# Self-attention passes 2 to 5 as a loop of two turns, and fewer waits in front of scores and weighted values

## The chip, the cores and the metric

The kernel is one program for one core of a Trainium2 chip. TensorE (PE), VectorE (DVE), ScalarE (ACT), GpSimd (POOL) and SyncE (SP, which only issues DMAs here) each run their own list of instructions and wait for each other through semaphores. The metric is the time of one execution on the device in microseconds (us): 799.34 us before the change, the median of 3 runs (797.63 to 799.75). A profiled execution took 798.88 us; its records span 797.2 us, so 1.68 us lie outside the span.

## The reference

One decoder layer in float32 over 32 sequences of 64 tokens and 512 features. What is computed:

```python
def reference(x, ctx_4096, ...):
    x = x + _L0_attn_ref(_layernorm(x), Wq, bq, Wk, bk, Wv, bv, Wo, bo)      # causal, 32 heads of 16
    x = x + _L0_xattn_ref(_layernorm(x), ctx_4096, ...)                       # windows of 16 positions, 8 heads
    x = x + _L0_ffn_ref(_layernorm(x), ...)                                   # shared FFN + 2-of-8 routed FFN, layernorm
    return x

def _L0_attn_ref(x, Wq, bq, Wk, bk, Wv, bv, Wo, bo):
    q = (x @ Wq.T + bq).reshape(b, l, h, hd).transpose(0, 2, 1, 3)            # k, v likewise
    scores = jnp.einsum('bhqd,bhkd->bhqk', q, k) / math.sqrt(hd)
    scores = jnp.where(causal, scores, -jnp.inf)
    out = jnp.einsum('bhqk,bhkd->bhqd', jax.nn.softmax(scores, axis=-1), v)
    return out.transpose(0, 2, 1, 3).reshape(b, l, d) @ Wo.T + bo
```

Only the first of the three parts, the self-attention, is changed, and of the second the place where its constants are made.

## The kernel before

The self-attention runs in eight passes (`DUOS` = 8), numbered d = 0 to 7. A pass takes 256 tokens (four sequences), in two halves p = 0 and 1 of 128 tokens. Every matrix product with a weight is split in three (`split3`, line 119: high by high, low by high, high by low). On TensorE one pass goes through these steps (the loop `for d in range(DUOS)` in `tensor`):

1. `scores(d, 0)`: 16 matmuls that write the causal mask into the four score banks (line 615), then the matmuls of keys and queries (line 623).
2. `out_projection(d-1, 1)` of the pass before, `values(d, 0)`, and K of the next pass (`transposed(d + 1, "K", c)`), with the transposes of the probabilities (`prob_transposes`, line 634) between them.
3. `attend(d, 0)`: the weighted values (line 648), then `scores(d, 1)`.
4. `transposed(d + 1, "Q", 0)`, `out_projection(d, 0)`, `values(d, 1)`, the rest of Q of the next pass, `prob_transposes(d, 1, r)`.
5. `attend(d, 1)` and `x_transposes(d + 2, p)` (line 579), the transposed input of the pass after the next.

The PSUM banks that these steps fill are shared by a table of units (`work`: X0, X1, K0 to K3, Q0 to Q3, V0, V1, P00 to P13, O0, O1, Y0, Y1), with four pairs of semaphores, `a_work_full0` to `3` and `a_work_freed0` to `3`. `wait_free` waits until a unit's bank is empty, `wait_read(unit, m)` until the reader of this unit in pass m has done. Since units share semaphores, the value waited for is a count over all the units in front. `score_freed[r]` says that VectorE has read score bank r.

ScalarE takes the K, Q, probability and attention results out of PSUM (`a_kT` is K; line 360 writes the transposed probabilities to `a_stage`). VectorE does the softmax sums and the layernorm. POOL scales the probabilities (line 294), adds the bias row to the residual (line 290) and, in passes 1, 2, 3 and 5, also makes a part of the constants that the window attention needs (`window.constants`, parts 0 to 3). SP issues three kinds of DMA per pass near each other: the next input `a_xin` (512 KB, line 246), the finished rows from `a_yo` (line 237) and the residual `a_xres` (line 239).

All eight passes are straight code: each engine's list has every pass written out. The window attention (14 of its 16 steps) and the expert part use loops already (`steps`, line 90): a register holds the step, and a wait on a count is done with a register computed for it. TensorE's compiled program has 12,037 instructions (a matmul is a weight load and a multiply; 770,368 bytes, 64 each); the body of its window loop has 999 of them and one pass of the self-attention 943.

Of the kernel before, what the change touches and what calls it, by code (L numbers as in the profile page):

```python
# [40 lines left out]
class Banks:  # L41
# [38 lines left out]
    def freed_sem(self, unit):  # L80
        return self.freed[self.at[unit]]

# [56 lines left out]
def attention_phase(nc, ctx, sems, psum, consts, x, wqT, bq, wkT, bk, wvT, bv, woT, bo, y, out, spare):  # L139
# [68 lines left out]

    def sync(sp, window):
# [47 lines left out]
    def gpsimd(pool, window):  # L257
# [52 lines left out]
        for d in range(DUOS):  # L310
            if d > 0:
                bias_residual(d, 0)
            for r in range(4):
                normalise(d, 0, r)
            if d + 2 < DUOS:
                rstd_of(d + 2)
            if d == DUOS - 2:
                window.add_norm(0)
            if d == DUOS - 1:
                window.add_norm(1)  # L320
                window.spread_keys(0)
# [3 lines left out]
            if d in (1, 2, 3, 5):  # L325
                window.constants({1: 0, 2: 1, 3: 2, 5: 3}[d])

    def scalar(act, window):
        def x_hi(m, p):
            work.wait_full(act, f"X{p}", m)  # L330
            act.activation(xT[m % 2][0][:, :, p * P:(p + 1) * P], work.tile(f"X{p}")[:].rearrange("p (k t) -> p k t", k=KC),
# [7 lines left out]
        def k_out(m, c):  # L339
            work.wait_full(act, f"K{c}", m)  # L340
            for e in range(2):
                ins = act.activation(kT[m % 2][:, c, e, :], work.tile(f"K{c}")[:, 0:2 * P], ACT.Identity,  # L342
# [12 lines left out]
        def probT_out(m, p, r):  # L355
            u = f"P{p}{r}"
            work.wait_full(act, u, m)
            if m == 0:
                act.wait_ge(w_lo, 4)
# [10 lines left out]
        for p in range(2):  # L370
            x_hi(0, p)
# [8 lines left out]
        for c in range(4):  # L380
            k_out(0, c)
# [4 lines left out]
        for p in range(2):  # L386
            x_hi(1, p)
# [3 lines left out]
        for d in range(DUOS):  # L391
            more = d < DUOS - 1
# [5 lines left out]
            if more:  # L398
                for c in range(2):
                    k_out(d + 1, c)  # L400
            for r in range(2):
                probT_out(d, 0, r)
            if more:
                k_out(d + 1, 2)
            for r in range(2, 4):
                probT_out(d, 0, r)
            if more:
                k_out(d + 1, 3)
# [13 lines left out]
            if d + 2 < DUOS:  # L422
                for p in range(2):
                    x_hi(d + 2, p)
            if d == DUOS - 2:
                window.scale_biases()
        window.weights_high()
        window.rows_high(1)

    def vector(dve, window):  # L430
# [16 lines left out]
        def x_lo(m, p):  # L447
            wait(dve, xhi_ready, 2 * m + p + 1)
            dve.tensor_tensor(xT[m % 2][1][:, :, p * P:(p + 1) * P],
                              work.tile(f"X{p}")[:].rearrange("p (k t) -> p k t", k=KC), xT[m % 2][0][:, :, p * P:(p + 1) * P].bitcast(F32), ALU.subtract)\  # L450
# [52 lines left out]
        for p in range(2):  # L503
            x_lo(0, p)
# [9 lines left out]
        for p in range(2):  # L514
            x_lo(1, p)
# [11 lines left out]
        def softmax(m, p, done):  # L527
# [3 lines left out]
            if done >= 0:  # L531
# [5 lines left out]
        for d in range(DUOS):  # L537
            more, two = d < DUOS - 1, d + 2 < DUOS
# [9 lines left out]
            if d == DUOS - 2:  # L548
# [9 lines left out]
            if d == DUOS - 2:  # L558
# [8 lines left out]
            if two:  # L567
                for p in range(2):
                    x_lo(d + 2, p)
# [3 lines left out]
    def tensor(pe, window):  # L573
        def x_transposes(m, p):
# [3 lines left out]
            for c in range(KC):  # L578
# [1344 lines left out]
```

## Time and profile before

| | |
|---|---|
| median of 3 runs | 799.34 us (797.63 to 799.75) |
| profiled execution, its own time | 798.88 us |
| its span | 797.2 us |
| PE busy | 758.4 us, 95% of the span |
| DVE, ACT, POOL busy | 66%, 55%, 44% |
| instruction packets of queue q8 | 47, 0.77 MB |

The profile gives, for each engine, busy time and idle time, and for each idle stretch what ended it. `<-ACT a_stage L360` after an idle time means that the engine waited for ScalarE's instruction on line 360, which writes `a_stage`. `<-issue` means that no other engine and no DMA that the profile shows was waited for: the engine itself had not issued the instruction. PEclk, or the last but two column of a table by stretch, is the clock that TensorE was granted, as a share of full speed. One pass of the self-attention takes some 33 us, the whole phase somewhat over a third of the span. The instructions themselves are fetched from memory by DMA: the queue of TensorE's is q8, with one packet of 16 KB, that is 256 instructions, each.

### The profile page before, as it was taken

The page shows a single profiled execution, that of the slowest core. Times are in us where ns is not written, and L with a number is a line of the kernel's source. Part 1 is how long each engine was busy: PE and PEld are TensorE (multiplying, and loading weights), DVE is VectorE, ACT ScalarE, POOL GpSimd, SP SyncE. Part 2 cuts the span into 40 slices and gives each one's busy share as a digit, 9 for nine tenths or more (in the row PEclk, how much of TensorE's full clock was granted, in tenths as well). Part 3 has the DMA queues.
Part 4 walks back from the last instruction along what each step waited for, and adds up shares of the span by engine and source line. Part 5 has one row for each costly group of instructions (what it writes and reads, how often), then busy time and mean ns, then how long its engine had stood idle before and what let it go on. Part 6 is the DMA issues. An engine that isn't in the chain of part 4 may idle for free.

```text
span 797.2 us, 30741 instructions
## 1 busy us (share of the span) xinstructions
PE 758.4 (95%) x13009; PEld 652.3 (82%) x13009; DVE 522.4 (66%) x1104; ACT 437.7 (55%) x918; POOL 351.8 (44%) x398
## 2 busy tenths in 40 slices
PE   8899998999999887999999999999999999999995
PEld 8788887888888666888788888767799899898894
DVE  5778886777787787787777777743646346345342
ACT  6645454554545447999998889876242232232230
POOL 3523343442344344466445444415554354363362
PEclk9999999999999999999999999999999999999998
DMA  8110202023110112262322324305021021020110
GB/s 285 59 56 28 68 14 81 2 82 112 41 54 28 42 49 63 97 219 66 115 82 66 120 77 159 94 30 198 1 80 55 24 79 53 26 79 16 37 54 27
DMA packets 31599, 58.15 MB, mean 73 GB/s; under 512 B 3888, under 2 KB 4272, under 8 KB 31536
## 3 DMA queue, kind: packets, MB, share of 16 engines
q1 hardware_dynamic: 31536, 57.25, 21.5%
q8 instruction: 47, 0.77, 0.4%
q14 instruction: 16, 0.13, 0.1%
HBM read 44.65 MB, written 12.58 MB: 72 GB/s over the span
## 4 chain that ended last, share of the span: by engine, by line
PE 84%; ACT 6%; DVE 5%; issue 3%; DMA 1%; POOL 1%; POOLq 0%; ACTq 0%; DVEq 0%
PE bank L119 50%; PE bank L1269 7%; PE bank L1291 5%; PE bank L1256 4%; PE bank L1222 3%; PE bank L634 3%; PE bank L648 2%; PE bank L623 2%; PE bank L1307 2%; ACT a_stage L360 1%; PE bank L1249 1%; PE bank L1301 1%; ACT a_kT L342 1%; DVE a_stage L472 1%; DVE a_mx L470 1%
## 5 line engine op out<-in xcount | busy, mean ns | idle before, releaser
L294 POOL TENSOR_TENSOR a_stage<-a_stage,a_rs 128x512 f32<-128x512 f32 x64 | 65.5, 1045 | 109.1 <-DVE a_rs L480 109.1
L1602 ACT ACTIVATE c_relu<-bank 128x256 f32<-128x256 f32 x64 | 24.4, 381 | 95.5 <-PE bank L119 95.5
L353 ACT ACTIVATE a_stage<-a_stage 128x512 f32<-128x512 f32 x64 | 40.2, 630 | 66.3 <-DVE a_stage L472 65.9
L1103 DVE TENSOR_REDUCE b_mx<-bank 128x8 f32<-128x384 f32 x128 | 67.8, 550 | 12.2 <-PE bank L1256 12.1
L119 PE MATMUL bank<-e_xT_hi,e_up_hi 128*128 128x256 f32 x256 | 72.6, 284 | 1.3 <-ACT e_lat_f L1432 0.7
L1027 ACT ACTIVATE b_probT<-bank 128x512 f32<-128x512 f32 x128 | 66.3, 605 | 12.2 <-PE bank L1269 12.1
L119 PE MATMUL bank<-e_xT_hi,e_up_lo 128*128 128x256 f32 x256 | 72.4, 283 | 0.0
L119 PE MATMUL bank<-e_xT_lo,e_up_hi 128*128 128x256 f32 x256 | 72.4, 283 | 0.0
L948 POOL TENSOR_TENSOR b_kmask<-b_k_flat,b_place_of 128x1024 f32<-128x1024 f32 x32 | 60.0, 1895 | 24.6 <-PE bank L1256 24.6
L1107 DVE TENSOR_TENSOR b_prob<-bank,b_mx 128x384 f32<-128x384 f32 x128 | 67.4, 548 | 0.0
L1269 PE MATMUL bank<-ident,b_prob 128*128 128x128 f32 x512 | 62.6, 275 | 2.2 <-ACT b_vaug L1014 1.6
L1269 PEld LDWEIGHTS bank<-ident,b_prob 128*128 128x128 f32 x512 | 56.0, 141 | 7.7 <-issue 7.4
L1552 POOL TENSOR_TENSOR c_hid_lo<-c_hidden,c_hid_hi 128x256 fp32r<-128x256 f32 x64 | 54.3, 863 | 14.8 <-ACT c_hid_hi L1606 14.4
L1291 PEld LDWEIGHTS bank<-b_vaug,b_probT 128*32 128x32 f32 x4096 | 41.4, 109 | 21.3 <-issue 17.6
L1022 ACT ACTIVATE b_prob<-b_prob 128x384 f32<-128x384 f32 x128 | 58.6, 532 | 0.0
L1291 PE MATMUL bank<-b_vaug,b_probT 128*32 128x18 f32 x4096 | 46.8, 186 | 5.0 <-issue 4.0
L119 PEld LDWEIGHTS bank<-e_xT_hi,e_up_hi 128*128 128x128 f32 x256 | 49.1, 192 | 2.6 <-ACT e_lat_f L1432 1.5
L119 PE MATMUL bank<-c_down_hi,c_hid_hi 128*128 128x512 f32 x128 | 49.9, 390 | 0.4 <-issue 0.4
L119 PE MATMUL bank<-c_down_hi,c_hid_lo 128*128 128x512 f32 x128 | 50.0, 390 | 0.0
L119 PE MATMUL bank<-c_down_lo,c_hid_hi 128*128 128x512 f32 x128 | 49.9, 390 | 0.0
L1014 ACT ACTIVATE b_vaug<-bank 64x256 f32<-64x256 f32 x128 | 49.2, 384 | 1.1
L119 PEld LDWEIGHTS bank<-e_xT_lo,e_up_hi 128*128 128x128 f32 x256 | 49.1, 192 | 0.3
(217 smaller groups left out, 2161.6 us busy)
## 6 DMA issues: line engine op xcount, KB each, us to landing
a_xin<-in_x SPq DMA_DIRECT2D x8, 512.0 KB, 3.9
a_xres<-in_x SPq DMA_DIRECT2D x16, 256.0 KB, 3.5
after_attention<-a_yo SPq DMA_DIRECT2D x16, 256.0 KB, 2.2
b_xin<-after_attention SPq DMA_DIRECT2D x16, 256.0 KB, 2.7
b_xres<-after_attention SPq DMA_DIRECT2D x16, 256.0 KB, 2.7
b_cin<-in_ctx SPq DMA_DIRECT2D x16, 256.0 KB, 2.6
b_cin_v<-in_ctx SPq DMA_DIRECT2D x16, 256.0 KB, 2.6
after_window<-b_yo SPq DMA_DIRECT2D x16, 256.0 KB, 2.4
```

Of the source, the lines that this page charges most:

```text
L119: last = pe.matmul(out, lhs(a, c), rhs(b, c), start=start and n == 0, stop=stop and n == len(passes) - 1)
L294: pool.tensor_tensor(prob[:, r], prob[:, r], rs[:, r].unsqueeze(2).to_broadcast([P, GH, SEQ]), ALU.mult).then_inc(prob_ready, 1)
L353: act.activation(prob[:, r], prob[:, r], ACT.Exp).then_inc(exp_done, 1)
L948: ins = pool.tensor_tensor(kmask[:, e:e + 2, PADL:PADL + DIM], k_flat[:].unsqueeze(1).to_broadcast([P, 2, DIM]), place_of[:, e:e + 2].unsq ...
L1014: ins = act.activation(vaug[e * KROWS:(e + 1) * KROWS, v * 8 + h * 4:v * 8 + h * 4 + 4, :, e * XHD:(e + 1) * XHD], work.tile(u)[v * KROWS: ...
L1022: act.activation(prob[p][:, r, :, 0:KEYS], prob[p][:, r, :, 0:KEYS], ACT.Exp).then_inc(exp_done, 1)
L1027: act.activation(probT[:, r], work.tile(u)[:].rearrange("p (g t) -> p g t", t=P), ACT.Copy)\
L1103: dve.tensor_reduce(mx[:, r, :], scores_of(r), AX_X, ALU.max).then_inc(mx_ready, 1)
L1107: dve.tensor_tensor(prob[p][:, r, :, 0:KEYS], scores_of(r), mx[:, r].unsqueeze(2).to_broadcast([P, 2 * HQ, KEYS]), ALU.subtract)\
L1269: ins = pe.transpose(work.tile(u)[:, g * P:(g + 1) * P], prob[p][:, r, 2 * g:2 * g + 2, :], ident[:])
L1291: ins = pe.matmul(work.tile(u)[j * QB:(j + 1) * QB, at:at + VC], probT[:, r, 2 * s + pair, j * QB:(j + 1) * QB], vaug[:, blk, g, :], start ...
L1552: pool.tensor_tensor(hid[1][:, c, :], hidden[:, c % 2, :], hid[0][:, c, :].bitcast(F32), ALU.subtract)\
```

## The change

On PE, DVE, ACT and POOL the eight passes go through a new function `passes`: 0 and 1 straight, 2 to 5 as a loop of two turns with two passes in a turn, 6 and 7 straight. SP keeps its straight list. Inside the loop the pass number is a register, so a count waited for is computed with register instructions in front of the wait. The buffers that went by `m % 2` now go by a number `b` that is known when the program is built.

On TensorE the waits in front of scores are fewer and earlier. Before, `scores(m, 0)` waited for all eight K and Q units and `scores` for each score bank in front of its first mask. Now `before_scores` waits for Q2, Q3, Q1 and K3 and for the four score banks together. It stands ahead of the last transpose of X (for p = 0) or the last matmul of `attend` (for p = 1). `attend` waits for two or three units in place of five, and K0 for X0 alone.

On POOL the window constants are made in passes 0 (parts 0 and 1), 1 (part 2) and 6 (part 3).

```diff
+LOOPED = (2, 5)
+def passes(eng, slot):
+    first, last = LOOPED
+    for d in range(first):
+        slot(d, d % 2)
+    with eng.Fori(0, (last - first + 1) // 2) as turn:
+        for d in (first, first + 1):
+            slot(2 * turn + d, d % 2)
+    for d in range(last + 1, DUOS):
+        slot(d, d % 2)
...
-            if d in (1, 2, 3, 5):
-                window.constants({1: 0, 2: 1, 3: 2, 5: 3}[d])
+            if not looped(d) and d in (0, 1, 6):
+                for part in {0: (0, 1), 1: (2,), 6: (3,)}[d]:
+                    window.constants(part)
+        passes(pool, slot)
...
         def x_transposes(m, p):
             wait(pe, xln_ready, 2 * m + p + 1)
             work.wait_free(pe, u, m)
             for c in range(KC):
+                if p == 1 and c == KC - 1:
+                    if looped(m) or m >= 2:
+                        before_scores(m - 1, 0)
                 ins = pe.transpose(work.tile(u)[:, c * P:(c + 1) * P], xln[:, p, c * P:(c + 1) * P], ident[:])
...
             if u == "K0":
-                for p in range(2):
-                    work.wait_read(pe, f"X{p}", m)
+                work.wait_read(pe, "X0", m)
...
-        def scores(m, p):
+        def before_scores(m, p):
             if p == 0:
-                for c in range(4):
-                    work.wait_read(pe, f"K{c}", m)
-                    work.wait_read(pe, f"Q{c}", m)
+                for u in ("Q2", "Q3", "Q1", "K3"):
+                    work.wait_read(pe, u, m)
             for r in range(ROWS):
                 wait(pe, score_freed[r], 2 * m + p)
+        def scores(m, p, parity):
+            for r in range(ROWS):
                 rows = slice(r * QH, (r + 1) * QH)
...
             u = f"O{p}"
             work.wait_free(pe, u, m)
-            work.wait_read(pe, f"V{p}", m)
-            for r in range(ROWS):
-                work.wait_read(pe, f"P{p}{r}", m)
+            for last in (("P01", "P03"), ("V1", "P12", "P13"))[p]:
+                work.wait_read(pe, last, m)
             for g in range(GROUPS):
                 for r in range(ROWS):
                     for b in range(2):
+                        if p == 0 and (g, r, b) == (GROUPS - 1, ROWS - 1, 1):
+                            before_scores(m, 1)
                         ins = pe.matmul(...)
...
-        for d in range(DUOS):
+        def slot(d, b):
...
+        passes(pe, slot)
```

TensorE's compiled program has 10,147 instructions after the change. The body of the new loop has 1,974: two passes of 943 and 88 more, nearly all of them on registers. Counted in groups of 256 from the program's start, which is how the 16 KB packets cut it, the body begins with the last 11 instructions of group 8, holds groups 9 to 15 and ends in group 16, at two thirds of it.

On TensorE, before, this stood between the weighted values of pass 2 (`attend(2, 1)`) and the scores of pass 3 (a row without a wait is a run of equal matmuls; `a_causal` is the mask):

```order
L648 MATMUL bank<-a_stage,a_vbd 32x64 [waits a_work_freed3,a_work_freed0,a_work_freed2,a_work_freed1]
L648 MATMUL bank<-a_stage,a_vbd 32x64 x31
L579 MATMUL bank<-ident,a_xln 128x128 [waits a_work_freed1,a_xln_ready]
L579 MATMUL bank<-ident,a_xln 128x128 x3
L579 MATMUL bank<-ident,a_xln 128x128 [waits a_work_freed2,a_xln_ready]
L579 MATMUL bank<-ident,a_xln 128x128 x3
L615 MATMUL bank<-a_causal,ident_b 32x512 [waits a_work_freed0,a_work_freed3,a_work_freed2,a_work_freed1,a_score_freed0]
L615 MATMUL bank<-a_causal,ident_b 32x512 x3
L615 MATMUL bank<-a_causal,ident_b 32x512 [waits a_score_freed1]
```

In the changed kernel the same place at the end of the loop's body, between `attend` of its second pass and the branch back, with the first instructions behind the loop (ISA and REGISTER_ALU are instructions of TensorE's sequencer, on registers and waits):

```order
L682 MATMUL bank<-a_stage,a_vbd 32x64 x31
L38 ISA
L38 ISA [waits a_xln_ready]
L607 MATMUL bank<-ident,a_xln 128x128 [waits a_work_freed1]
L607 MATMUL bank<-ident,a_xln 128x128 x3
L38 REGISTER_ALU
L38 ISA [waits a_xln_ready]
L607 MATMUL bank<-ident,a_xln 128x128 [waits a_work_freed2]
L607 MATMUL bank<-ident,a_xln 128x128 x2
L38 REGISTER_ALU [waits a_work_freed0]
L38 REGISTER_ALU [waits a_work_freed1]
L38 REGISTER_ALU [waits a_work_freed2]
```

The eight transposes of X are where they were. The waits of the scores moved ahead of the last transpose, and register instructions came between. Directly behind these rows stand that last transpose (with the waits for the score banks), one REGISTER_ALU and the COMPARE_AND_BRANCH of the loop. In its first half a pass has this at `attend(d, 0)`, before:

```order
L648 MATMUL bank<-a_stage,a_vbd 32x64 [waits a_work_freed3,a_work_freed2,a_work_freed1]
L648 MATMUL bank<-a_stage,a_vbd 32x64 x31
L615 MATMUL bank<-a_causal,ident_b 32x512 [waits a_score_freed0]
L615 MATMUL bank<-a_causal,ident_b 32x512 x3
L615 MATMUL bank<-a_causal,ident_b 32x512 [waits a_score_freed1]
L615 MATMUL bank<-a_causal,ident_b 32x512 x3
```

and after, in the loop's first pass:

```order
L38 REGISTER_ALU
L38 REGISTER_ALU [waits a_work_freed2]
L38 REGISTER_ALU [waits a_work_freed3]
L682 MATMUL bank<-a_stage,a_vbd 32x64 [waits a_work_freed1]
L682 MATMUL bank<-a_stage,a_vbd 32x64 x30
L38 ISA
L682 MATMUL bank<-a_stage,a_vbd 32x64 [waits a_score_freed2,a_score_freed3,a_score_freed1,a_score_freed0]
L647 MATMUL bank<-a_causal,ident_b 32x512 x16
```

The four waits for the score banks stand in front of the last matmul of `attend` now, and the masks go without a wait.

## Rows read from the trace of the kernel before

**Rows 1.** The page: span, busy time, TensorE's granted clock, chain by engine.
```profile
span 797.2 us, 30741 instructions
...
PE 758.4 (95%) x13009; PEld 652.3 (82%) x13009; DVE 522.4 (66%) x1104; ACT 437.7 (55%) x918; POOL 351.8 (44%) x398
...
PE 84%; ACT 6%; DVE 5%; issue 3%; DMA 1%; POOL 1%; POOLq 0%; ACTq 0%; DVEq 0%
```

**Rows 2.** TensorE's waits, 25 to 300 us: waited for, total, times, longest.
```profile
PE bank L648 <- ACT a_stage L360: 3.6, 9, 0.8
...
PE bank L623 <- issue: 2.4, 1, 2.4
...
PE bank L119 <- issue: 1.3, 2, 1.0
```

**Rows 3.** Passes by stretch: length, busy times, PEclk, DMA share, GB/s.
```profile
57.80:91.00 33.20, 32.91 (x476) 29.24 (x475) 26.39 (x54) 17.01 (x33) 13.05 (x25) 1.00 0.16 45
91.00:124.10 33.10, 32.79 (x476) 28.98 (x475) 26.02 (x54) 16.95 (x33) 13.61 (x20) 1.00 0.16 53
124.10:161.40 37.30, 34.62 (x479) 30.46 (x479) 27.85 (x54) 17.08 (x33) 14.59 (x15) 0.95 0.10 32
161.40:195.50 34.10, 32.76 (x473) 29.03 (x472) 26.05 (x54) 16.68 (x33) 11.63 (x12) 1.00 0.22 67
195.50:229.10 33.60, 33.08 (x473) 29.15 (x472) 26.18 (x54) 17.08 (x33) 15.63 (x22) 1.00 0.24 84
128.20:132.50 4.30, 4.30 (x18) 3.38 (x13) 4.16 (x7) 1.42 (x3) 0.71 (x1) 0.60 0.01 4
```

**Rows 4.** TensorE in order of time, 121.9 to 129.6 us: start, length, instruction.
```profile
124.46 0.47 PE L623 MATMUL bank<-a_kT,a_qT 32*64 32x128 f32 x16
127.33 0.98 PE L623 MATMUL bank<-a_kT,a_qT 32*64 32x128 f32 x48 [2.40 <-issue]
```

**Rows 5.** DMA by queue: whole span (page), then 25 to 125 us.
```profile
q8 instruction: 47, 0.77, 0.4%
...
q8 instruction: 10, 0.16, 0.6%
```

**Rows 6.** SP in order of time: its transfers at passes 3 and 4.
```profile
120.67 0.38 SPq L246 DMA_DIRECT2D a_xin<-in_x  x1
...
159.64 0.38 SPq L246 DMA_DIRECT2D a_xin<-in_x  x1
160.06 1.10 SPq L237 DMA_DIRECT2D after_attention<-a_yo  x1
```

**Rows 7.** DMA, 159 to 166.1 us: issue to landing.
```profile
a_xin<-in_x SPq DMA_DIRECT2D x1, 512.0 KB, 5.2
after_attention<-a_yo SPq DMA_DIRECT2D x1, 256.0 KB, 5.4
```

**Rows 8.** DMA by queue, 330 to 505 us, and a turn of the window loop.
```profile
q1 hardware_dynamic: 9984, 19.14, 33.1%
q14 instruction: 2, 0.02, 0.0%
...
346.70:361.20 14.50, 14.11 (x478) 11.66 (x476) 11.04 (x25) 14.36 (x31) 9.33 (x7) 1.00 0.35 112
```

**Rows 9.** TensorE in order of time in the window loop, 351.5 to 353.2 us.
```profile
352.67 0.21 PE L1291 MATMUL bank<-b_vaug,b_probT 128*32 128x18 f32 x2 [0.26 <-issue]
```

**Rows 10.** TensorE's waits, 300 to 330 us, then 505 to 530 us.
```profile
PE bank L1256 <- issue: 3.0, 2, 1.8
...
PE bank L1256 <- issue: 1.3, 1, 1.3
PE bank L1269 <- issue: 0.7, 1, 0.7
```

**Rows 11.** POOL in order of time, 52 to 62 us, then 154 to 163 us.
```profile
59.63 1.29 POOL L290 TENSOR_TENSOR a_xres<-a_xres,a_bo_row 128x512 f32<-128x512 f32 x1 [6.34 <-DMA a_xres<-in_x]
...
156.74 2.03 POOL L915 MEMSET b_vaug<- 128x2304 f32 x1
```

More of the change, by code:

```diff
@@ L207, in attention_phase, with looped @@
     ohi_ready = sem("ohi_ready")
+    def looped(m):
+        return not isinstance(m, int)
     def sync(sp, window):
@@ L314, in gpsimd @@
                 normalise(d, 0, r)
-            if d + 2 < DUOS:
+            if looped(d) or d + 2 < DUOS:
                 rstd_of(d + 2)
-            if d == DUOS - 2:
+            if not looped(d) and d == DUOS - 2:
                 window.add_norm(0)
-            if d == DUOS - 1:
+            if not looped(d) and d == DUOS - 1:
                 window.add_norm(1)
@@ L357, in probT_out @@
             work.wait_full(act, u, m)
-            if m == 0:
+            if not looped(m) and m == 0:
                 act.wait_ge(w_lo, 4)
@@ L386, in scalar, with slot @@
         for p in range(2):
-            x_hi(1, p)
+            x_hi(1, 1, p)
         for h in range(2):
             split_weight("o", h)
-        for d in range(DUOS):
-            more = d < DUOS - 1
+        def slot(d, b):
+            more = looped(d) or d < DUOS - 1
             if not more:
@@ L421, in scalar @@
             o_hi(d, 1)
-            if d + 2 < DUOS:
+            if looped(d) or d + 2 < DUOS:
                 for p in range(2):
-                    x_hi(d + 2, p)
-            if d == DUOS - 2:
+                    x_hi(d + 2, b, p)
+            if not looped(d) and d == DUOS - 2:
                 window.scale_biases()
+        passes(act, slot)
         window.weights_high()
@@ L535, in softmax, with slot @@
                 row_sum(m, p, r)
-        for d in range(DUOS):
-            more, two = d < DUOS - 1, d + 2 < DUOS
+        def slot(d, b):
+            more, two = looped(d) or d < DUOS - 1, looped(d) or d + 2 < DUOS
             if more:
@@ L547, in vector @@
                 window.layernorm(d + 2 - DUOS)
-            if d == DUOS - 2:
+            if not looped(d) and d == DUOS - 2:
                 window.groups()
@@ L557, in vector @@
             values_out(d, 1)
-            if d == DUOS - 2:
+            if not looped(d) and d == DUOS - 2:
                 window.apply_norm(0)
@@ L568, in vector @@
                 for p in range(2):
[L569 removed]
+                    x_lo(d + 2, b, p)
+        passes(dve, slot)
         window.apply_norm(1)
@@ L655, in out_projection @@
             work.wait_read(pe, f"O{p}", m)
-            if m == 0:
+            if not looped(m) and m == 0:
                 pe.wait_ge(wo_lo, 2)
@@ L674, in tensor, with slot @@
             for c in range(4):
-                transposed(0, name, c, halves)
+                transposed(0, 0, name, c, halves)
         for p in range(2):
             x_transposes(1, p)
-        for d in range(DUOS):
-            more = d < DUOS - 1
+        def slot(d, b):
+            more = looped(d) or d < DUOS - 1
             if not more:
                 window.key(0)
-            scores(d, 0)
+            if not looped(d) and d in (0, DUOS - 1):
+                before_scores(d, 0)
+            scores(d, 0, b)
             if not more:
                 window.query(0)
-            if d > 0:
+            if looped(d) or d > 0:
                 out_projection(d - 1, 1)
```

66 lines of the change are left out of this document (33 added, 33 removed).

## The prediction

> **What bounds the kernel now.** The page comes first. TensorE is busy 95% of the span and makes up 84% of the chain that ended last [rows 1], so only what moves TensorE's own stream counts. Then comes the list of what TensorE waited for in the attention [rows 2]. Two kinds of entry matter: ScalarE's copies of the probabilities in front of the weighted values, 3.6 us in 9 waits, and "issue", 2.4 us in one wait and 1.3 us in two, where no engine was waited for. Third comes the phase cut into passes [rows 3]. The passes at 57.8 and 91.0 take 33.20 and 33.10 us, mean 33.15. The three behind take 37.30, 34.10 and 33.60, that is 4.15, 0.95 and 0.45 us too much, 5.55 us in all, with the same matmuls in them. TensorE in order of time [rows 4] shows where most of it lies: 16 of the 64 score matmuls of pass 3 have run, nothing runs for 2.40 us, the rest goes on at 127.33. Just behind, from 128.20, the granted clock is 0.60 over 4.30 us [rows 3], between the two levels, so most of that stretch ran at 1.2 GHz in place of 2.4: 4.30 x 0.40 = 1.7 us are lost. 2.4 + 1.7 makes the 4.15. What TensorE did before the clock fell is that idle time.
>
> What was missing at 124.93 was, as I read it, the code itself. TensorE's instructions arrive in 16 KB packets on q8, 47 over the span and 10 in 25 to 125 us [rows 5]: one for every 256 instructions, 3.7 per pass. Mostly that is hidden. It shows where a boundary falls among short matmuls (scores and weighted values), or where the packet meets SP's three transfers, and those were issued from 120.67 on [rows 6].
>
> **The change, part by part.** Sums are made against the profiled execution, 798.88 us, 0.46 below the median of the runs.
>
> *Stalls of the straight code.* Passes 2 and 3 are fetched once, passes 4 and 5 not again if the code is kept. In all cases the boundaries move: the waits taken out of passes 0 and 1 shift what follows, and the loop takes 1,890 instructions out behind it. The 4.15, 0.95 and 0.45 us hang on where a boundary falls. The last two lie in passes 4 and 5, which have no boundary of their own in the straight sense any more: gone. The first one's boundary stays among the scores of pass 3, but the one ahead of it comes earlier by some 0.7 us of work, and the packet could get in before SP's burst. I take it as gone, and price its staying as a rival. Sum: -5.55 us, bounds -1.4 (only the last two) to -5.55.
>
> *The turn of the loop.* This decides the sign. The branch goes back 1,974 instructions, to the last 11 of a group that lies eight groups before the one at work. Is this code still there? The window loop shows that TensorE keeps code: in 330 to 505 us, about 12 turns of 14.50 us, q8 is absent from the queues [rows 8]. But its body is 999 instructions, four to six groups. Nothing in the trace shows more than six kept, and the new body touches nine and has asked for the tenth. If it is not kept, the turn must fetch with nothing asked for ahead. It comes at the end of pass 3, where pass 4 starts at 161.4 now [rows 3]; SP has issued its burst from 159.64, and the input of it takes 5.2 us, to 164.8 [rows 6, 7]. So the fetch waits up to 3.5 us behind it, and costs between 1.0 us (the longest issue wait of a boundary without a burst, rows 2) and 2.4 us (the one with, rows 4); the second group is then needed 11 instructions later. I take 3.5 + 1.3 = 4.8 us idle and, since an idle time of 2.4 us was followed by the low clock, the same 1.7 us: 6.5 us. Lower bound for a miss: 2.4 without loss of clock. Upper bound: 3.5 + 2.4 for the first group, 2.4 for the second, 1.7 clock: 10.0. If the code is kept: 0.1 us, as TensorE shows no idle time that returns with the turns in the window loop, whose turns are 14.50 us with 14.11 busy [rows 8].
>
> The Trainium skill (Runtime: NRT & Kernel Launch, section Instruction fetch mechanics) says that TensorE has room for 2,048 instructions, a FIFO filled in blocks of 256, and that a taken branch to code outside "the current 2-page window" forces a fetch before execution goes on. The window loop contradicts two pages: its turns reach back four groups without a packet on q8 [rows 8]. By the 2,048 alone the 1,974 would fit, and the turn would be free; by whole blocks, nine and the one asked for ahead do not fit into eight, and it would be fetched. Its rule on branches taken at its word would also make the turn a miss.
>
> *Register instructions and earlier waits on TensorE.* The loop adds 88 per turn, 176 in all. Most stand in front of matmuls of 256 or 512 columns with a queue of work ahead, which covers them. Bare are those among short matmuls, in front of `attend`, of its last matmul and of the last transposes. The nearest row is the window loop's own form of this, waits hoisted before the last weighted-values matmul: 0.26 us idle [rows 9]. Two such places of a pass, at half that for the shorter lists: 0.25 us per looped pass, 1.0 us for four. Against this stand the waits that went (eight units to four, five to two or three), which the straight passes gain; none was a wait for time, since the units left out are read before the ones kept. Bounds: -0.3 (only the gain, on the nearest grain) to +2.1 (0.26 at two places, four passes). If the cover of the longer matmuls were not there, it would be 88 more per turn in full: a rival below. I take +1.0. The 3.6 us behind ScalarE's copies [rows 2] stay: `attend` waits for the same last copy, P03 or P13.
>
> *Boundaries that come anew.* Passes 6 and 7 and all behind them are cut at other places. Two boundaries now fall among the scores, in pass 6 and at the start of pass 7. By the waits of such boundaries without a burst (1.0 and 0.3, from 1.3 in two, rows 2) I add 1.0 us; bounds 0 and 2.4. The window part's first and last steps wait 3.0 us in two and 1.3 + 0.7 us now [rows 10], for the same reason; they are cut elsewhere, and I find about as many boundaries among short matmuls: 0, bounds -2 and +2.
>
> *POOL's constants.* Parts 0 and 1 go behind pass 0, ahead of the residual add that starts at 59.63 after 6.34 us idle; they take less than 5 us together. Part 2, 2.03 us and about 1 more, goes from pass 3 to pass 1, where POOL idles likewise [rows 11]. POOL is busy 44% [rows 1]. Cost 0: the idle time hides it. Were the cover gone, POOL's scaling of the first probabilities would be late by at most a microsecond. The loops on VectorE, ScalarE and POOL have short bodies and add registers in engines busy 66%, 55% and 44% [rows 1]: 0.
>
> Sum: -5.55 + 6.5 + 1.0 + 1.0 = +2.95. 798.88 + 2.95 = 801.8; the runs' median lies 0.46 above the profiled one, so 802 us.
>
> **The rivals.**
> A, the forecast: the turn misses once, 802 us; 798 to 806 by its own bounds (turn 2.4 to 10.0).
> B, not slower: the code is kept, the turn costs 0.1. -5.55 + 0.1 + 1.0 + 1.0 = -3.45, so 795.4, and 795.9 by the median. For it: the window loop keeps all of its body, and 1,974 instructions are only twice that. Against: no row shows nine groups kept. It decides at the first turn: if pass 4 starts within half a microsecond of its last transpose, B holds.
> C, slower still: the turn misses, and the stall at the scores of pass 3 stays with its clock loss, as SP's burst moves with the passes: 802 + 4.15 = 806. For it: the boundary stays at nearly the same instruction. Against: the packet ahead of it is asked for earlier.
> D: TensorE's sequencer becomes the bound in the looped passes. If the 88 instructions of a turn were bare at half of what the hoisted group costs (0.26 us for some five [rows 9], 0.05 each, 176 x 0.05 = 8.8 us in place of 1.0), the time would be 802 + 7.8 = 810. Against: the window loop, with registers throughout, idles 0.4 us in 14.5 [rows 8].
> That the change doesn't do what it says holds in part already: in front of the scores no row of TensorE's waits names an engine that was late there [rows 2], so fewer waits free little.
>
> **How the numbers follow.** A 0.50, B 0.30, C 0.13, D 0.07. No change means within 0.3%, 2.4 us: 796.9 to 801.7. A lies half beyond it, as it sits on the upper edge: 0.26 slower, 0.22 same, 0.02 faster. B gives 0.22 faster and 0.08 same. C and D are slower, 0.20. Together faster 0.24, same 0.30, slower 0.46. Range 795 to 807: A whole, B but for its best end, C up to its middle, and D left out. Cases of both signs hold most of the chance; A's own range is 798 to 806.
>
> **What would show it.** In the changed profile q8 carries 39 or 40 packets if the body is kept (10,147 / 256 = 39.6) and about eight more if the turn fetches it all again, one or two more if only the missing groups. TensorE's list in order of time has one "issue" wait of 3 to 7 us at 155 to 160 us right in front of the masks, with a granted clock near 0.6 behind it (A), or none (B). The stretch of scores in pass 3 has its 2.4 us (C) or not. The passes in the loop take 33.15 + 0.25 us elsewhere; 35 us each would be D. The idle times in front of line 360's copies stay near 3.6 us in 9. The prediction is wrong if the turn is free, or if the boundary stalls come back at other places for more than the 1.0 us set down.

## The result and the profile after

The changed kernel takes 808.54 us, the median of 4 runs (806.55 to 811.33); the kernel before takes 798.96 us beside it (797.63 to 799.75, 4 runs). The ratio is 1.0104, 95% interval 1.0062 to 1.0147: 9.6 us slower by the medians. 802 us was forecast, with a range up to 807. The direction came out as forecast, the size did not. The profiled execution took 810.19 us with a span of 808.5 us, so the two profiles lie 11.3 us apart.

The page of the changed kernel answers to [rows 1, 5]: span; busy time; instruction packets; chain by engine.

```profile
span 808.5 us, 31039 instructions
...
PE 765.3 (95%) x13009; PEld 658.4 (81%) x13009; DVE 521.8 (65%) x1104; ACT 438.5 (54%) x918; POOL 351.0 (43%) x398
...
q8 instruction: 49, 0.80, 0.4%
...
PE 80%; DVE 6%; issue 6%; ACT 4%; POOL 3%; DMA 1%; POOLq 0%; ACTq 0%; DVEq 0%
```

TensorE is still the bound, but "issue" makes 6% of the chain where it made 3% [rows 1]. And q8 carries 49 packets, two more than before [rows 5], although the program has 1,890 instructions fewer. Ten of them lie between 158 and 232 us, that is from the end of the loop's first turn to the end of its second:

```profile
q8 instruction: 10, 0.16, 0.9%
```

These ten are the nine groups that the body touches and the one asked for ahead, all fetched a second time. The other 39 are what a program of 10,147 instructions (39.6 groups) takes by the count of the kernel before, which has 12,037 (47.0 groups) and 47 packets.

The passes of the changed kernel by stretch, the columns as in [rows 3]:

```profile
91.30:124.80 33.50, 33.15 (x473) 29.05 (x472) 26.23 (x54) 17.02 (x33) 11.62 (x12) 1.00 0.18 64
124.80:162.20 37.40, 33.06 (x475) 29.36 (x474) 27.89 (x56) 17.72 (x34) 11.61 (x12) 1.00 0.18 57
162.20:200.30 38.10, 35.28 (x477) 30.57 (x477) 24.77 (x51) 16.32 (x31) 11.60 (x12) 0.91 0.10 25
200.30:233.50 33.20, 33.01 (x481) 29.35 (x481) 27.15 (x54) 16.97 (x33) 12.85 (x13) 1.00 0.27 96
233.50:267.90 34.40, 33.38 (x478) 28.71 (x478) 25.04 (x52) 16.70 (x33) 14.18 (x21) 1.00 0.12 40
163.10:169.90 6.80, 4.70 (x80) 3.54 (x81) 2.04 (x4) 0.63 (x1) 0.42 (x1) 0.50 0.01 2
```

These are passes 2 to 6 (pass 3 ends in the turn) and the stretch at the low clock behind the turn. TensorE in order of time at the turn of the loop shows what fills them:

```profile
156.96 1.09 PE L607 MATMUL bank<-ident,a_xln 128*128 128x128 f32 x8
162.20 0.40 PE L647 MATMUL bank<-a_causal,ident_b 32*32 32x512 bf16 x5 [4.14 <-issue]
165.20 0.64 PE L647 MATMUL bank<-a_causal,ident_b 32*32 32x512 bf16 x11 [2.61 <-issue]
165.77 2.01 PE L655 MATMUL bank<-a_kT,a_qT 32*64 32x128 f32 x64
```

The transposes of X end the first turn. Then TensorE issues nothing for 4.14 us, then 5 of the 16 masks, then nothing for 2.61 us. The 64 scores take 2.01 us, where they take 1.21 us in a pass that nothing disturbs, because the granted clock is 0.50 from 163.1 to 169.9, TensorE's level of 1.2 GHz.

The sum over the two profiles, a comparison of one execution with one. Without the 4.14 us, pass 3 takes 33.26 us where it took 37.30 (-4.0). Pass 4 takes 38.10, of which 33.15 are a pass and 4.95 belong to the turn; it took 34.10 (-0.95). Pass 5 takes 33.20, it took 33.60 (-0.4). So the turn costs 4.14 + 4.95 = 9.1 us. Pass 2 is longer by 0.4. Pass 6 is longer by 1.2, of which 0.73 are an issue wait among its scores:

```profile
250.21 0.95 PE L655 MATMUL bank<-a_kT,a_qT 32*64 32x128 f32 x45
251.89 0.65 PE L655 MATMUL bank<-a_kT,a_qT 32*64 32x128 f32 x19 [0.73 <-issue]
```

Pass 7 and the end of the phase are longer by 2.1 us (from the scores of pass 7 to the first masks of the window part: 267.86 to 292.46 in place of 262.26 to 284.75), in which lies a stretch at the low clock. The window and expert parts are longer by 3.6 us. Together with 0.3 us ahead of pass 2 that is -5.4 + 9.1 + 0.4 + 1.2 + 2.1 + 3.6 + 0.3 = 11.3 us.

Part of the 11.3 us is luck of the first profile of before. The same code profiled a second time took 804.55 us: it has the 2.4 us at the scores of pass 3 again, and the low clock at 0.50 in five places between 30 and 330 us where the first one had it in one. The changed kernel's second profile took 809.33 us and is nearly a copy of its first (6.5 us idle at the turn in place of 6.75). So this second pair lies 4.8 us apart. The runs of the kernel before, over all comparisons made here, lie between 796.87 and 805.12 us.

### The profile page after: what moved, and what is told of

It is laid out like the page before. It is cut to its first block, busy times and chain, and to the rows that moved or that the text cites. A ratio compares the mean times of both kernels' runs of the same rounds, so it can differ in the third digit from the quotient of the medians.

```text
span 808.5 us, 31039 instructions
## 1 busy us (share of the span) xinstructions
PE 765.3 (95%) x13009; PEld 658.4 (81%) x13009; DVE 521.8 (65%) x1104; ACT 438.5 (54%) x918; POOL 351.0 (43%) x398
## 4 chain that ended last, share of the span: by engine, by line
PE 80%; DVE 6%; issue 6%; ACT 4%; POOL 3%; DMA 1%; POOLq 0%; ACTq 0%; DVEq 0%
PE bank L134 46%; PE bank L1307 7%; PE bank L1329 5%; PE bank L1294 4%; PE bank L1260 3%; PE bank L666 2%; PE bank L682 2%; PE bank L655 2%; POOL a_stage L312 2%; PE bank L1345 2%; DVE a_stage L495 1%; DVE a_mx L493 1%; PE bank L1339 1%; PE bank L1287 1%; ACT a_stage L381 1%
## 5 line engine op out<-in xcount | busy, mean ns | idle before, releaser
L493 DVE TENSOR_REDUCE a_mx<-bank 128x8 f32<-128x512 f32 x64 | 43.7, 682 | 11.8 <-PE bank L655 11.3
```

What stands on the lines that cost most here:

```text
L493: dve.tensor_reduce(mx[:, r, :], s, AX_X, ALU.max).then_inc(mx_ready, 1)
```

## The experiments

### 1. The change without its loops

The changed kernel with straight code in place of `passes`; the waits and POOL's constants as changed.

```diff
 def passes(eng, slot):
-    first, last = LOOPED
-    ...
+    for d in range(DUOS):
+        slot(d, d % 2)
```

> The changed kernel with all eight passes as straight code on every engine: the earlier and fewer waits and the moved window constants alone. Theory (the loop costs, through the fetch at its turn): the two idle times of 4.1 and 2.6 us in front of and among the masks of pass 4 and the low clock behind them are gone; the group boundaries are within ten instructions of the kernel before, so its stalls in passes 3 to 5 come back: 797 to 800 us, ratio 0.998 to 1.001. Rival (the earlier waits cost, or the time is lost elsewhere): 802 us or more.

802.79 us against 800.85 us, ratio 1.0014 (0.9992 to 1.0036): no difference. The median is above the 797 to 800 us expected and inside the rival's 802 or more, but the kernel before took 800.85 us beside it. The fewer and earlier waits and the moved constants are worth nothing that can be measured, and the loss belongs to the loops. Its 47 packets on q8 are those of before. But the boundary stalls are not: with six instructions fewer ahead of it, pass 4 has an issue wait of 1.9 us among its scores, which the kernel before has not, and pass 3 has one of 2.2, which comes behind 19 of the scores where it came behind 16: three matmuls, that is six instructions, later. Where a boundary falls is worth as much as what was changed.

### 2. A loop that never turns

```diff
-LOOPED = (2, 5)
+LOOPED = (2, 3)
```

> The changed kernel with passes 2 and 3 alone in the loop, so that it makes one turn and never branches back; passes 4 to 7 are straight. The waits on registers stay in two passes, the jump goes. Theory (the jump back is what costs): no idle time over 1 us in front of the masks of pass 4, boundaries of passes 4 to 7 near those of the kernel before: 796 to 801 us. Rival (register instructions or entering the loop cost): passes 2 and 3 alone are longer than 33.3 us each and the time is 803 us or more.

804.56 us, ratio 1.0063 (1.0033 to 1.0093), the profiled run 800.89 us. The idle time at the turn is gone. Its issue waits in the attention are those of straight code (3.8 us in 2 at the scores). With one turn the pass number is known when the program is compiled, and the body has 1,935 instructions in place of 1,974, so it does not test the registers in full. The time lies above the 796 to 801 us expected and in the rival's range (803 us or more), though not with the rival's sign: pass 2 takes 33.1 us, and pass 3 is longer than 33.3 us as in straight code, by the stall of a boundary. The time is not explained; I can't say which part of it is the stalls of this cut and which the runs' spread, as its profiled run (800.89 us) was the fastest of its eight (up to 810.46). It is inconclusive beyond the idle time.

### 3. TensorE straight, the others looped

```diff
         def slot(d, b):
             ...
-        passes(pe, slot)
+        for d in range(DUOS):
+            slot(d, d % 2)
```

> The changed kernel with TensorE's passes straight; VectorE, ScalarE and POOL keep their loops. Theory (only TensorE's turn costs): no issue wait over 0.3 us at the masks of pass 4 other than a boundary's, passes 2 and 3 no longer than 33.2 and boundary stalls as in straight code, 799 to 803 us. Rival (the others' loops cost too): ScalarE's copies or POOL's scaling are late by a microsecond or more at the turn, and the time is above 803.

800.86 us against 800.39, ratio 0.9989 (0.9965 to 1.0013). The loops on VectorE, ScalarE and POOL cost nothing that can be measured, so the loss is TensorE's. One thing of theirs shows: pass 2 takes 33.50 us here too (from 92.84 to 126.34 us), as in the changed kernel, where 33.2 us at most was expected; in straight code on all engines (experiment 1) it takes 33.1. So the 0.4 us of pass 2 come with the loops of these engines and not with TensorE's.

### 4. The turn without SP's burst

```diff
+            if d == 4:
+                sp.dma_start(xin[:], x_d[6]).then_inc(x_loaded, 16)
+            if d == 3:
+                wait(sp, xln_ready, 12)
-            if d + 3 < DUOS:
+            if d + 3 < DUOS and d != 3:
                 wait(sp, xln_ready, 2 * d + 6)
```

> The changed kernel with the input transfer of 512 KB of pass 3 issued on SP behind the store of the pass's second half, in pass 4, so that no burst runs while the loop turns; nothing changes on the other engines. Theory (two fetches, one after the other, made longer by the burst): idle of about 2.3 us for each group, 4.5 in place of 6.75 us, the clock may fall less: 803 to 806 us. Rival (the burst has no part in it): the same 4.1 and 2.6 us, 808 us.

809.48 us, ratio 1.0098 (1.0067 to 1.0128). TensorE in order of time at the turn:

```profile
157.28 1.09 PE L611 MATMUL bank<-ident,a_xln 128*128 128x128 f32 x8
161.81 0.40 PE L651 MATMUL bank<-a_causal,ident_b 32*32 32x512 bf16 x5 [3.43 <-issue]
165.15 0.64 PE L651 MATMUL bank<-a_causal,ident_b 32*32 32x512 bf16 x11 [2.94 <-issue]
```

3.43 + 2.94 = 6.4 us idle, with the 512 KB at 174.3 us and not near the turn; it was 6.75 with them. The unchanged code varies by 0.25 us itself (6.5 in its second profile), so the burst is 0.4 us of it at most, and the rival holds. From 157 to 166 us the data queues carried only the end of a 256 KB residual input, issued at 155.5 us and landed 3.7 us later. A group that TensorE has not asked for ahead costs about 3 us on such quiet queues. That the second is asked for only once the first has come is how I read the two waits in a row. The low clock behind is the same.

### 5. The body moved against the groups of 256

Fulfilled waits on TensorE ahead of the first K product shift all that follows. Two of them make one instruction.

```diff
+        for _ in range(16):          # 32 in the second kernel
+            pe.wait_ge(const_step, 4)
         for name, halves in (("K", 1), ("Q", 3)):
```

> The changed kernel with 16 waits that are already fulfilled (8 instructions) added on TensorE at the start, so that the loop's body begins 3 instructions into a group of 256 and covers eight groups in place of nine. Theory a (eight groups are kept, whatever was asked for ahead): the turn costs under 0.3 us and the time is 797 to 800. Theory b (fewer than eight whole groups are kept behind the one asked for ahead): the turn misses again, 6 to 7 us idle in two or one idle times (the second falls away when the target group is nearly whole: then 4 us), q8 near 48 packets; 804 to 809 us.

807.95 us, ratio 1.0079 (1.0062 to 1.0096). The shift by 8 instructions was too small: one mask runs before the second idle time of 2.49 us in place of five. The target of the branch lay 11 instructions ahead of the end of a group, so 3 of them were still left there, the expectation had it on the wrong side of the boundary, and the body was still cut into nine. The second kernel shifts by 16:

> The changed kernel with 32 fulfilled waits (16 instructions) on TensorE at the start. With 8 of them the first stall behind the turn still came after one mask, so the target then lay 3 instructions ahead of a boundary; now it lies some 4 behind one and the body of 1,976 is cut into eight groups. Theory a (eight groups are kept): no idle time over 0.5 us at the turn, about 800 us. Theory b (the group asked for ahead pushes out the first): 3.4 to 4.1 us idle in front of the masks, but the second idle time of 2.5 to 3 us is gone from among them, since the target's group is nearly whole; q8 49 packets, about 805 us.

806.25 us in its one run. TensorE at the turn:

```profile
164.07 0.66 PE L647 MATMUL bank<-a_causal,ident_b 32*32 32x512 bf16 x16 [4.22 <-issue]
164.66 1.76 PE L655 MATMUL bank<-a_kT,a_qT 32*64 32x128 f32 x50
```

Now all 16 masks run behind one idle time of 4.22 us; the second one is gone, and q8 has 48 packets (49 were expected): one fewer, as the body touches one group fewer. Theory b holds: a body in eight groups is not kept either, while a ninth is asked for ahead.

### 6. A shorter body

In the looped passes the K and Q products leave out their two low parts, which takes 128 instructions out of a pass (the next one leaves out more, to have six groups).

```diff
+                if looped(m):
+                    for k in range(half):
+                        ins = pe.matmul(..., w[0][...], xT[b][0][...], ...)
+                    continue
                 ins = split3(pe, ...)
```

> As the last one, and in the looped passes the K and Q products leave out their two low parts, so that the body has 1,720 instructions in seven groups, and eight with the one asked for ahead. The looped passes are about 7.7 us shorter each for the work left out. Theory (what fits with its next group into eight is kept): nothing over 0.5 us at the turn, q8 in the 39s. Rival (the room is smaller, or a jump back of this length always fetches): 3.4 us idle in front of the masks and q8 7 packets more.

> The looped passes leave out all low parts and half of the remaining chunks of K, Q, V and output products, so that the body has 1,496 instructions in six groups. If seven groups miss and six hit, the room is between; if both hit, the limit lies at eight or nine; if both miss, the 1,000 instructions of the window loop are another case: idle 3.4 us in front of the masks.

The seven-group body took 796.89 us, the six-group one 798.73 us (one run each, for less work). q8 has 38 and 37 packets. TensorE at the turn, seven groups:

```profile
159.76 1.09 PE L607 MATMUL bank<-ident,a_xln 128*128 128x128 f32 x8
160.85 0.44 PE L652 MATMUL bank<-a_causal,ident_b 32*32 32x512 bf16 x16
161.22 1.21 PE L660 MATMUL bank<-a_kT,a_qT 32*64 32x128 f32 x64
```

The turn costs nothing that a row shows: the masks start as the transposes end. The second turn needs no packet at all. Its DMA queues from 161 to 226 us have one line only:

```profile
q1 hardware_dynamic: 2838, 4.73, 21.5%
```

So seven groups and the one asked for ahead are kept, and eight and one are not. That the eighth place is taken by the group asked for ahead is a reading: room for seven groups and none ahead would look the same. Either way the cause of the 9.1 us at the turn is shown: 1,974 instructions are one group too many. What follows behind the loop (1.2 + 2.1 + 3.6 us) is read from profiles alone.

What a kept loop is worth was measured by the same reduced work in a loop and in straight code, on one chip:

> The kernel whose looped passes leave out the low parts of K and Q, with the seven-group body, timed against the same work in straight code (next run) on one chip. Theory (a body that is kept makes the turn free): 0.5 to 4 us faster than its straight form, by the boundary stalls that the kept code no longer has in passes 4 and 5. Rival (register instructions eat it): same or slower by 1 us.

> The same computation as the last one (K and Q of passes 3 to 6 without their low parts) with all eight passes straight, groups of 256 fetched throughout: q8 about 45 packets, boundary stalls of 1 to 2.5 us in two or three passes, 797 to 801 us. If it is not slower than the loop, keeping code in a loop has no value here.

794.52 us (ratio to the kernel before 0.9911, 0.9879 to 0.9942) against 796.84 us (0.9941, 0.9918 to 0.9963). The medians lie 2.3 us apart for the loop, but the intervals overlap, so the gain is likely and not clear of none. Some 2 us is what is to be had from the idea, and it needs a body of at most seven groups.

### 7. The kernel before and the kernel after once more

> The kernel before itself, for a second profile of the same code. Its first one had the low clock once after the start, at 128.9 us; the runs of this code spread over 797 to 804 us. Theory (stretches at the low clock come and go from run to run beside the stalls that the code fixes): the stall at the scores of pass 3 is there again within 0.5 us, and the number of low-clock stretches is another (2 to 4), the time 799 to 803. Rival (both are fixed by the code): one stretch, 799 us.

> The changed kernel itself, for a second profile. Theory: the idle times of 4.1 and 2.6 us at the turn and the low clock behind them are there again within 0.7 us; the low clock at 279 us, near 323 and at 562 may be absent, each with 1.7 to 3.4 us; 804 to 811 us.

804.55 and 809.33 us. The kernel before had five stretches at the low clock where two to four were expected, and was slower than the 799 to 803 us expected. The second profile of the kernel before, four of the stretches at the low clock (columns as above):

```profile
35.00:38.30 3.30, 3.30 (x17) 3.30 (x17) 3.19 (x8) 1.21 (x3) 2.08 (x3) 0.50 0.01 2
277.30:280.60 3.30, 3.30 (x112) 2.69 (x120) 1.12 (x2) 0.60 (x1) 3.30 (x3) 0.50 0.03 7
311.40:314.70 3.30, 3.30 (x17) 3.30 (x16) 3.30 (x8) 1.79 (x4) 0.76 (x1) 0.50 0.24 84
321.70:325.00 3.30, 3.30 (x18) 3.30 (x16) 3.30 (x6) 2.36 (x4) 3.30 (x2) 0.50 0.02 5
```

The first profile has 1.00 in all four. At half speed each loses at most half of its 3.3 us, so four of them lose up to 6.6 us (an estimate), which covers the 5.7 us between the two executions. They come behind waits of TensorE of 0.3 to 2.1 us, which the first profile has too: its wait for K in pass 0, the waits for POOL in pass 7, the first two window steps. The changed kernel was steadier than expected: its low clocks at 163, 279, 323 and 562 us are in both profiles, so the expectation that some would be absent was wrong.

### 8. What would be faster

If a packet behind the burst costs the 2.4 us of pass 3 [rows 4], moving the burst should save them in the kernel before. SP issues the input once the values of the next pass are made:

```diff
             if d > 0:
                 store(d - 1, 1)
+            store(d, 0)
             if d + 3 < DUOS:
                 wait(sp, xln_ready, 2 * d + 6)
+                work.wait_full(sp, "V0", d + 1)
                 sp.dma_start(xin[:], x_d[d + 3]).then_inc(x_loaded, 16)
-            store(d, 0)
```

> The kernel before (straight, its own waits), with SP's order changed alone: the 512 KB input of a pass is issued once the values of the next pass are made (V0 full), not at the end of the pass; the instruction streams of the other engines are the same, so are the group boundaries. Theory (the boundary among the scores of pass 3 costs 2.4 us and a low clock because the packet waits behind this burst): that stall falls under 0.5 us and its low clock goes; the ones of 1.0 and 0.2 us in passes 4 and 5 stay: 4 us less, ratio 0.995. Rival (a boundary among the scores costs this whatever the DMA engines do): 2 us idle in pass 3 as before, ratio 1.000.

```profile
126.08 0.43 PE L616 MATMUL bank<-a_causal,ident_b 32*32 32x512 bf16 x16
126.44 1.21 PE L624 MATMUL bank<-a_kT,a_qT 32*64 32x128 f32 x64
```

The masks and the 64 scores of pass 3 run through: the wait among them and the low clock behind are gone, as the theory had it. The ratio is 0.9989 (0.9971 to 1.0006), 1.4 us of the 4 us expected, and not clear of no change. In its profile the granted clock is 0.50 at 35, 271, 308 and 318 us, where the first profile of before had none.

So the next kernel gives TensorE work in the waits of pass 7, transposes of the identity into a bank that the real ones overwrite:

```diff
+            work.wait_free(pe, u, m)
+            if m == DUOS - 1:
+                for _ in range(FILL[p][r]):              # 3 to 7; 6 ahead of attend
+                    pe.transpose(work.tile(u)[:, 0:P], ident[:], ident[:])
             wait(pe, prob_ready, 8 * m + 4 * p + r + 1)
-            work.wait_free(pe, u, m)
```

> The kernel before with the quieter order on SP (input issued after the next values), and in pass 7 TensorE fills its waits: 3 to 7 transposes of the identity into the bank that the real ones overwrite, in front of each group of probability transposes, 6 in front of the weighted values. Theory (the low clock near 277 us follows these broken waits): no low clock between 265 and 300 us, 1.5 to 3 us less than the quiet kernel without the fill, 796 to 799. Rival (the clock falls there whatever TensorE does, or the fill delays the real work): 800 or more.

Pass 7, first without the fill and then with it:

```profile
259.44:284.02 24.58, 21.76 (x293) 16.27 (x292) 19.27 (x38) 9.28 (x15) 9.78 (x9) 0.86 0.08 23
```
```profile
258.20:282.38 24.18, 22.54 (x321) 17.44 (x320) 19.27 (x38) 9.29 (x15) 9.80 (x9) 1.00 0.08 24
```

With the fill the clock is 1.00 over the stretch, and the other engines are as busy as before. That the fill did it isn't shown. The first profile of the kernel before has 1.00 there without any fill and takes 22.49 us (262.26 to 284.75), 1.7 less than the filled pass; 1.06 of these are an issue wait among the scores of pass 7, where the fill moved a boundary to. Of the 15 profiles without fill, 11 have the low clock in this pass and 4 don't; the two with fill (this and the next kernel) don't. 798.86 us against 800.39, ratio 0.9981 (0.9958 to 1.0003): no difference. The last kernel adds fulfilled waits under the 512-column value products of passes 4 to 7, to move the boundaries of the window part:

```diff
+        if pad is not None and n % 3 == 1:
+            for _ in range(pad[1]):                      # 6 in passes 4 to 7, 0 before
+                pe.wait_ge(pad[0], 4)
         last = pe.matmul(out, lhs(a, c), rhs(b, c), ...)
```

> The last one with 6 fulfilled waits in each chunk of the value products of passes 4 to 7, hidden under 512-column matmuls, so that the window loop starts at 0.2 of a group of 256 in place of 0.83. Theory (the issue waits of 1.8 and 1.2 us at the window's first scores depend on where the boundary falls): one or both are under 0.5 us and 1.5 us go; the added waits cost under 0.3 us per pass. Rival: they return at other instructions, same as the last one.

796.04 us against 800.39, ratio 0.9941 (0.9917 to 0.9965): faster than both kernels. Its profile does not bear the reason out that was given: the issue waits at the window's first scores went, and others came at its weighted values, 2.5 us in 3. Part of the gain of this cut is not explained.

## Why the prediction was wrong

The mechanism of the forecast case came about, but two terms of its sum were too small: the turn, 6.5 us put down and 9.1 measured, and what the moved boundaries cost behind the loop, 1.0 us put down and 6.9 measured. Together they fell short by 8.5 us. The other terms nearly cancel, and +2.95 us was forecast where the two profiles differ by 11.3.

**What bounds it, and the stalls of the straight code.** Right. The 2.40 us were code that had not come: they moved with the boundaries, and they went when the burst was moved (experiment 8). -5.55 us was put down; the passes show -4.0, -0.95 and -0.4, that is -5.4. The -0.95 rests on taking pass 4 as 33.15 us without the turn.

**The turn of the loop.** The forecast case came about: the code was not kept, two groups came one after the other, the clock fell behind, and q8 had ten packets more than the 39 or 40 of a kept body, where about eight more were named as the sign. The term was mis-sized: 6.5 us put down, 9.1 us measured, within the upper bound of 10.0. The step that failed here is the working of the 4.8 us idle. It took 3.5 us of waiting behind SP's burst and 1.3 us for the fetch itself. The input was in fact issued at 154.78 us and landed 5.5 us later, 2.2 us behind the last transpose. The runs show that it hardly matters: on quiet queues the first group costs 3.4 us and the second 2.9 (experiment 4), and the burst 0.4 together. The 1.0 and 2.4 us of [rows 2, 4] were taken as the price of a fetch, but they are only what was left of one asked for ahead; the second group, which the bound held, was left out of the value taken. The clock's part was 1.7 put down, 2.3 measured (9.1 - 6.75), since the stretch was twice as long as the one taken for a measure.

**Will it be kept.** The argument from rows, nine groups and one ahead against at most six shown, leaned the right way (a miss at the turn in A and C, 0.63 together, against 0.30 for B), and the C and D cases did not come. The room is eight groups, one of them for what is asked for ahead, as far as experiments 5 and 6 tell. By the Trainium skill (Runtime: NRT & Kernel Launch, Instruction fetch mechanics) TensorE has room for 2,048 instructions in blocks of 256; the trace agrees with that size, counted in whole groups. Its "2-page window" for branches does not hold for TensorE here: a body in seven groups turned without a packet.

**Register instructions and earlier waits.** +1.0 put down. The looped passes show +0.4 in pass 2 and 0.1 or less in passes 3 and 5, and the 0.4 are the other engines' (experiment 3): TensorE's are hidden, and the others', put down as 0, are not quite. The prediction took the 0.26 us of [rows 9] as the nearest row; this was too dear by half. (The 8.8 us of D are worked out at the full 0.05 us per instruction, not at half of it as its sentence says.)

**Boundaries that come anew, and all behind the phase.** +1.0 put down and 0 for the window part; measured are +1.2 in pass 6, +2.1 in pass 7 and +3.6 behind, 6.9 us. This is the larger miss, and the sentence on what would prove the prediction wrong names it. The stall in pass 6 was forecast. In pass 7 it is the low clock from 279 us, which came to the kernel before too in its second profile, for half as long. Behind it two things were not looked at. One is again the low clock, at 323 and 562 us, for 3.4 us each. The other is in the expert part, where no boundary hurts TensorE itself. TensorE's waits there, before and then after:

```profile
PE bank L119 <- DVE c_hidden L1677: 0.6, 1, 0.6
```
```profile
PE bank L134 <- DVE c_hidden L1715: 2.1, 1, 2.1
```

VectorE waits for `e_xin`, a reload of the last rows stored, and SP holds it back until that store has landed. The DMA view of this store, in the changed kernel and in the one shifted by 8 instructions:

```profile
q8 instruction: 1, 0.02, 2.4%
...
after_window<-b_yo SPq DMA_DIRECT2D x1, 256.0 KB, 3.3
```
```profile
after_window<-b_yo SPq DMA_DIRECT2D x1, 256.0 KB, 2.0
```

In the first a code packet falls into the store. SP's wait for it is 2.9 us against 1.6. The same store can be read in all 17 profiles of this study. Where the packet starts 0.9 us behind the store's issue the wait is 2.9, 2.9 and 3.6 us (the changed kernel twice, and experiment 4); where it starts with the issue, 2.2; where 1.9 us behind it, 1.8; in the twelve profiles with none so near, 1.6 each. That the packet holds the store up is the reading of this; moving the packet alone was not tried. The low clocks (up to 1.7 us each, an estimate from half speed over 3.4 us) and the late reload (1.5 us) make more than the 3.6 us, since TensorE's issue waits in the window part fell, from 9.0 us to 8.0.

**The base of the sum.** The sum stood on one profiled execution that happened to have the low clock once, and on a median of 3 runs. Later medians of the same code were 800.4 to 801.9 us. That enters the 11.3 us between the profiles. It may enter the 9.6 us between the medians too, since the 798.96 us beside the changed kernel are the median of 4 runs only. A range of 12 us around 802 had no room for it.

**The other side.** B, the kept body, was given 795.9 us and 0.30. Its condition could not be met by this body. What it would bring was measured on less work at 2.3 us (with overlapping intervals), not 3.

## What to carry to other kernels

Count a loop's body in groups of 256 instructions of TensorE before making it: here six and seven groups turned free, and eight and nine left TensorE idle for 4.2 and 6.75 us at the jump back, with the low clock behind; with nine, quiet DMA queues made it 6.4. A stall that is left of a fetch asked for ahead is no price for one that is not. And where a change moves the code behind it, all of the rest of the program is cut anew, so ask of each part what its short matmuls and its transfers on the path do when a packet falls there; and take the base from two profiles where TensorE's clock comes and goes.

## What the runs showed of the hardware that was not expected

- A jump to code that is not kept cost TensorE 3.4 us for the first group and 2.9 us for the next, on nearly idle DMA queues; with a 512 KB transfer under way 4.1 and 2.6 us.
- After the miss the whole body was fetched again, group by group, with the one asked for ahead (ten packets from 158 to 232 us).
- The granted clock of the same code differs between executions: 0.50 in one stretch and in five, 798.88 and 804.55 us.
- A transfer of 256 KB took 3.3 us in place of 2.0 where a 16 KB code packet fell into it; that the one caused the other is the nearest reading, and was not tried by itself.
